# A two-layer transformer pipeline on one core: rows kept in three homes, first rows loaded twice, second layer's normalised rows in their own buffers

**Trace summary.** One profiled execution on the slowest core, in us unless ns is written; L12 is line 12 of the kernel. 1 busy time (PEld: TensorE's weight loads), 2 busy tenths in 40 slices (PEclk: granted clock), 3 DMA queues, 4 the chain that ended last, 5 costly groups with the idle time before them and its releaser, 6 DMA issues.

```text
span 2030.2 us, 32312 instructions
## 1 busy us (share of the span) xinstructions
PE 1891.0 (93%) x11186; PEld 1251.1 (62%) x11186; DVE 1418.2 (70%) x2458; ACT 1063.1 (52%) x1661; POOL 961.6 (47%) x1054
## 2 busy tenths in 40 slices
PE   4969899999999999999999999999999999999997
PEld 3857566665656667565666756666665666656532
DVE  9546676777667777666776767677776767776674
ACT  2332454646555564645655455564655546465566
POOL 4454445454453544536355443635535454544551
PEclk7989999999999999999999999999999999999999
DMA  3001001101010010101101010110101011010110
GB/s 118 1 11 42 33 32 36 38 30 40 32 51 33 31 40 31 39 33 43 38 22 50 31 43 33 39 38 26 46 30 48 32 35 39 29 41 31 42 55 32
DMA packets 60049, 75.71 MB, mean 37 GB/s; under 512 B 14065, under 2 KB 34544, under 8 KB 59888
## 3 DMA queue, kind: packets, MB, share of 16 engines
q1 hardware_dynamic: 58096, 71.55, 10.2%
q10 hardware_dynamic: 768, 1.05, 0.2%
q0 software_dynamic: 1024, 1.05, 0.2%
HBM read 13.83 MB, written 8.39 MB: 11 GB/s over the span
## 4 chain that ended last, share of the span: by engine, by line
PE 71%; DVE 8%; ACT 4%; issue 3%; POOL 1%; SPq 1%; ACTq 0%; DMA 0%; POOLq 0%; DVEq 0%
PE dense L367 11%; PE dense L368 9%; PE dense L369 9%; PE max L797 8%; PE pv L827 6%; PE dense L719 5%; DVE negm L1346 5%; PE exp L811 4%; PE dense L744 4%; PE dense L749 4%; PE dense L782 2%; PE dense L737 2%; ACT pe_buf L1066 2%; DVE xnT L1159 2%; PE pv L849 2%
## 5 line engine op out<-in xcount | busy, mean ns | idle before, releaser
L1346 DVE TENSOR_REDUCE negm<-max 128x2 f32<-128x1024 f32 x485 | 592.6, 1222 | 244.5 <-PE max L797 242.4
L1066 ACT ACTIVATE pe_buf<-exp 128x1024 f32<-128x1024 f32 x477 | 489.6, 1026 | 412.1 <-PE exp L811 402.1
L797 PE MATMUL max<-KS,QS 48*128 48x512 f32 x970 | 233.8, 478 | 28.8 <-DVE negm L1346 21.8
L827 PE MATMUL pv<-pe_buf,V 128*17 128x512 f32 x1952 | 256.8, 598 | 0.9 <-ACT pe_buf L1066 0.8
L811 PE MATMUL exp<-QS,KS 50*128 50x512 f32 x954 | 205.8, 426 | 7.6 <-ACT pe_buf L1066 7.6
L1403 POOL TENSOR_TENSOR hv<-hv,rcp 128x704 f32<-128x704 f32 x64 | 88.9, 1389 | 257.3 <-DVE rcp L1136 257.3
L797 PEld LDWEIGHTS max<-KS,QS 48*128 48x128 f32 x970 | 91.2, 184 | 175.6 <-issue 80.7
L367 PE MATMUL dense<-Wgu,qT 128*128 128x352 f32 x512 | 182.2, 356 | 1.1 <-DVE x L1199 1.1
L1407 POOL TENSOR_TENSOR hv<-hv,hc 128x704 f32<-128x704 f32 (+1 forms) x80 | 131.9, 1648 | 89.0 <-DVE hc L1145 89.0
L369 PE MATMUL dense<-Wgu,qT 128*128 128x352 f32 x512 | 165.2, 323 | 0.0
L368 PE MATMUL dense<-Wgu,qT 128*128 128x352 f32 x512 | 165.1, 323 | 0.0
(11 more groups left out here) (232 smaller groups left out, 4104.1 us busy)
## 6 DMA issues: line engine op xcount, KB each, us to landing
QS<-parts SPq DMA_DIRECT2D x768, 32.0 KB
KS<-parts SPq DMA_DIRECT2D x736, 32.0 KB
x<-in_L_attn_x SPq DMA_DIRECT2D x16, 512.0 KB, 4.0
out<-y SPq DMA_DIRECT2D x16, 512.0 KB, 3.1
QS<-nmT ACTq DMA_DIRECT2D x128, 8.0 KB
KS<-parts POOLq DMA_DIRECT2D x32, 32.0 KB, 2.3
y<-in_L_attn_W_qkv SPq DMA_DIRECT2D x1, 768.0 KB, 7.7
pq<-in_L_ffn_w_down SPq DMA_DIRECT2D x1, 704.0 KB, 8.5
```

The lines of the kernel that those rows point to most:

```text
L797: last = nc.tensor.matmul(pair_bank[:, a, :], QS[r:r + KDATA, j, t * P:(t + 1) * P], KS[r:r + KDATA, j, :], start=True, stop=True)
L827: last = nc.tensor.matmul(into[q:q + D + 1, :], V1[:, par, m, h, :], pe_buf[:, v % NE, :], start=(m == 0), stop=(m == T - 1))
L1066: nc.scalar.activation(pe_buf[:, s:s + 2, :], pair_bank[:, :, :], ACT.Exp, scale=D ** -0.5).then_inc(exp_done, 1)
L1346: nc.vector.tensor_reduce(negm[:, g % 2, t, a:a + 2], pair_bank[:, :, :], AX.X, ALU.max, negate=True)\
```

**Starting point.**

- median of 3 runs: 2031.87 us (2031.41 to 2033.71)
- profiled execution: 2032.03 us, span 2030.2 us
- TensorE busy: 1891.0 us (93%)
- VectorE busy: 1418.2 us (70%)
- ScalarE busy: 1063.1 us (52%)
- GpSimd busy: 961.6 us (47%)
- granted TensorE clock, mean: 0.986

**Task.**

```python
x = L0_attn_x                                     # (16, 512, 256) float32
xn = layernorm(x)
x = x + attention1head(xn, W_qkv) + fp4_ffn(xn, w_gate, w_up, w_down)
xn = layernorm(x)
x = x + attention16heads_rope(xn, Wq, Wk, Wv) + soft_tree_ffn(xn, Wq_f, routers, leaf_values, Wout_w, Wout_b)
# fp4_ffn: rows, weights and silu(g)*u are quantised to FP4 in blocks of 16, then multiplied
# soft_tree_ffn: sigmoid gates of 8 levels -> products give 256 leaf weights -> leaf_values -> Wout
```

**Modification.**

`x` and `y` give way to `rows`, three homes of which batch b holds number b % 3 from load to store; `bias` adds in place. A new step `load_xn` loads the first rows of batches 1 to 15 also into `xn`, where they are normalised in place; the load into the home waits for the store of batch b-3. The second layer's normalised rows go to `xn1`, a part of `pq`, and their transposes to `qT`. The rotation's scratch moves from `v0` to `PT` and to a part of `hv`, whose padding is now cleared twice per batch. The banks are taken in turn through all batches instead of anew in each. Places, delays, and the positions at which the maxima come after the exponentials are set anew, and `keep_clock` issues 3 and 3 matmuls instead of 5 and 4.

```diff
 DENSE = {
-    -8: [("ln0_stats", 0)], -3: [("ln0_apply", 0), ("load", 0)],
-    0: [("qx_scale", 0), ("qx_amax", 0), ("xnT", 0), ("qx_magic", 0), ("xnT", 1)], 2: [("v0", 0)], 4: [("q0", 0)],
-    5: [("q0", 1), ("v0", 1)], 7: [("S0", 0)], 9: [("S0", 1)], 10: [("S0", 2)], 11: [("PT", 0), ("S0", 3)],
+    -46: [("load_xn", 0)], -7: [("ln0_stats", 0)], -3: [("ln0_apply", 0)], -1: [("load", 0)],
+    0: [("qx_scale", 0), ("qx_amax", 0), ("qx_magic", 0), ("xnT", 0)], 1: [("xnT", 1)], 2: [("v0", 0)],
+    4: [("q0", 0)], 5: [("q0", 1)], 6: [("v0", 1), ("S0", 0)], 8: [("S0", 1)], 10: [("S0", 2)],
...
-    44: [("D_half", 3)], 45: [("D", 3), ("ln1_stats", 3)], 46: [("ln1_apply", 3), ("xn1T", 0)],
-    47: [("xn1T", 1), ("bias", 0), ("QK", 0), ("QK", 1)], 49: [("gate", 0)], 53: [("gate", 1)],
+    45: [("D_half", 3), ("D", 3), ("ln1_stats", 3)], 46: [("bias", 0), ("ln1_apply", 3), ("xn1T", 0)],
+    47: [("xn1T", 1), ("QK", 0), ("QK", 1)], 49: [("gate", 0)], 52: [("gate", 1)],
...
 LATER = {
...
-        ("ln1_apply", 2): 4, ("ln1_stats", 2): 2, ("out", 0): 1, ("out", 1): 3, ("q0", 0): 1, ("qx_magic", 0): 4,
-        ("qx_scale", 0): 3, ("u", 2): 2, ("xn1T", 0): 1},
+        ("out", 1): 3, ("qx_magic", 0): 5, ("qx_scale", 0): 3, ("u", 2): 2, ("u", 3): 1, ("xn1T", 0): 1,
+        ("xnT", 0): 1},
...
-OFF_STACK = (2, 7, 16, 35)
-OFF_SPLIT = (29, 53, 65, 80)
+OFF_STACK = (2, 11, 16, 41)
+OFF_SPLIT = (35, 53, 66, 81)
 OFF_NM = (37, 54, 69, 85)
-OFF_FIN = (59, 76, 92, 109)
-OFF_STORE = 93
+OFF_FIN = (59, 76, 92, 108)
+OFF_STORE = 90
-MAX_LAST = (3, 8, 13, 21, 24, 25, 31, 33, 36, 37, 41, 44, 45, 46, 47, 49, 51, 53, 56, 58, 60, 63)
+MAX_LAST = (1, 8, 12, 13, 15, 16, 17, 20, 21, 23, 24, 25, 32, 39, 41, 44, 46, 48, 56, 57, 58, 60, 61, 63)
...
+def after(eng, sems, b, name, i):
+    if b >= 0:
+        k, n = PLACE[b, name, i]
+        eng.wait_ge(sems[k], n)
...
-        x = sb("x", [P, T, C])
-        y = sb("y", [P, 2, T, C])
+        rows = sb("rows", [P, 3, T, C])
...
-        rtmp = v0[:, :, :].rearrange("p t c -> p (t c)").rearrange("p (q n) -> p q n", q=2)
+        xn1 = pq[:, 2:4, :].rearrange("p q n -> p (q n)").rearrange("p (t c) -> p t c", t=T)
+        rtmp = [PT[:, :, :].rearrange("p m n -> p (m n)"), hv[:, :, :].rearrange("p a n -> p (a n)")[:, T * LEAVES:T * LEAVES + SEQ]]
...
+        def row(b):
+            return rows[:, b % 3, :, :]
+        def normed(b, L):
+            return xn if L == 0 and b > 0 else row(b)
...
+                        if step == "load_xn":
+                            after(sp, filled, b - 1, "xnT", 1)
+                            wait_apart(sp, passed[0], (qx["norm"], b - 1, 1, 1),
+                                       (xn_loaded, b - 1, 16, 0))
+                            sp.dma_start(xn[:, :, :], x_view[b]).then_inc(xn_loaded, 16)
                         if step == "load":
-                            wait_apart(sp, passed[0], (biased, b - 1, 1, 1),
+                            wait_apart(sp, passed[0], (wfilled, 0, 0, len(PREP)),
+                                       (y_stored, b - 3, 16, 32),
                                        (x_loaded, b, 16, 0))
-                            sp.dma_start(x[:, :, :], x_view[b]).then_inc(x_loaded, 16)
+                            sp.dma_start(row(b), x_view[b]).then_inc(x_loaded, 16)
...
                     if (step, i) == ("xn1T", 0):
-                        keep_clock(o, 5)
+                        keep_clock(o, 3)
...
-                        keep_clock(o, 4)
+                        keep_clock(o, 3)
...
-                nc.scalar.activation(xn[:, t, :], x[:, t, :], ACT.Identity, bias=shift[:, L, t:t + 1],
+                nc.scalar.activation((xn, xn1)[L][:, t, :], normed(b, L)[:, t, :], ACT.Identity, bias=shift[:, L, t:t + 1],
...
-                        elif t == 0:
-                            nc.vector.memset(hv[:, 0, FF:FB * P], 0.0)
+                        else:
+                            if t == 1:
+                                wait_for(dve, rope_k, b - 1, 6, 3)
+                            nc.vector.memset(hv[:, t, FF:FB * P], 0.0)
...
-                    wait_for(pool, y_stored, b - 2, 16, 32)
-                    nc.gpsimd.tensor_tensor(y[:, par, :, :], x[:, :, :], bias[:, :].unsqueeze(1).to_broadcast([P, T, C]),
+                    nc.gpsimd.tensor_tensor(row(b), row(b), bias[:, :].unsqueeze(1).to_broadcast([P, T, C]),
                                             ALU.add).then_inc(biased, 1)
```

More of the change, by code:

```diff
@@ L76 @@
 LATER = {
[4 rows of a table removed]
-        ("h_scale", 3): 1, ("leaf", 3): 1, ("leaf", 4): 1, ("leaf", 5): 1, ("ln0_apply", 0): 4, ("ln1_apply", 1): 8,
-        ("ln1_apply", 2): 4, ("ln1_stats", 2): 2, ("out", 0): 1, ("out", 1): 3, ("q0", 0): 1, ("qx_magic", 0): 4,
-        ("qx_scale", 0): 3, ("u", 2): 2, ("xn1T", 0): 1},
-    "gpsimd": {("bias", 0): 5, ("h_magic", 0): 3, ("h_magic", 1): 1, ("h_magic", 2): 5, ("h_magic", 3): 1,
-        ("h_scale", 0): 2, ("h_scale", 1): 2, ("h_scale", 3): 3, ("ln0_stats", 0): 1, ("ln1_stats", 1): 3,
-        ("ln1_stats", 3): 3, ("qx_magic", 0): 8, ("qx_scale", 0): 5, ("rope_q", 0): 1},
+    "scalar": {("PT", 3): 1, ("QK", 3): 1, ("S0", 0): 3, ("S0", 1): 2, ("S0", 2): 1, ("V1", 1): 3, ("g", 2): 2,
+        ("hT", 2): 1, ("leafT", 1): 1, ("ln1_apply", 0): 7, ("ln1_apply", 1): 4, ("ln1_apply", 2): 5,
+        ("part0", 0): 2},
+    "vector": {("D", 1): 1, ("D", 2): 4, ("PV0", 0): 2, ("PV0", 1): 1, ("PV0", 2): 3, ("S0", 0): 1, ("g", 2): 1,
+        ("g", 3): 1, ("g", 5): 2, ("g", 6): 1, ("hT", 0): 4, ("hT", 1): 4, ("hT", 2): 2, ("hT", 3): 3,
+        ("h_amax", 3): 1, ("h_magic", 2): 3, ("h_scale", 3): 1, ("leaf", 3): 1, ("leaf", 4): 1, ("leaf", 5): 1,
+        ("ln1_apply", 1): 8, ("ln1_apply", 2): 4, ("ln1_stats", 0): 1, ("ln1_stats", 2): 3, ("out", 0): 1,
+        ("out", 1): 3, ("qx_magic", 0): 5, ("qx_scale", 0): 3, ("u", 2): 2, ("u", 3): 1, ("xn1T", 0): 1,
+        ("xnT", 0): 1},
+    "gpsimd": {("bias", 0): 5, ("h_magic", 0): 1, ("h_magic", 1): 1, ("h_magic", 2): 7, ("h_magic", 3): 3,
+        ("h_scale", 0): 2, ("h_scale", 3): 2, ("ln1_stats", 1): 3, ("ln1_stats", 2): 5, ("ln1_stats", 3): 3,
+        ("qx_magic", 0): 10, ("qx_scale", 0): 5, ("rope_q", 0): 1},
 }
@@ L118, with steps @@
 NBANK = 3
-BANK, FILL_NO, ACT_NO = {}, {}, {}
-FILLS, ACT_FIRSTS = [0] * NBANK, [0] * NBANK
[L121 to L130, removed]
+EARLY = ("load_xn", "load", "ln0_stats", "ln0_apply", "qx_amax", "qx_scale")
+FIRST = -1
+def steps(chain, p, par, pos, dense, lead):
+    if p == FIRST and pos == 0:
+        for at in sorted(chain):
+            for step, i in chain[at] if at < 0 else ():
+                if step not in EARLY:
+                    yield 0, 0, step, i
+    if dense:
+        for step, i in chain.get(pos, ()):
+            yield p + 1, (par + 1) % 2, step, i
+    if lead:
+        for step, i in chain.get(pos - POSITIONS, ()):
+            yield p + 2, par, step, i
+PLACE, ACT_PLACE = {}, {}
+FILLS, ACT_FIRSTS = [0] * NBANK, [0] * NBANK
+for _p in range(FIRST, NBATCH - 1):
+    for _pos in range(POSITIONS):
+        for _b, _, _step, _i in steps(DENSE, _p, 0, _pos, True, _p + 2 < NBATCH):
+            for _name, _readers in FILLINGS.get(_step, ()):
+                _k = len(PLACE) % NBANK
+                FILLS[_k] += 1
+                PLACE[_b, _name, _i] = _k, FILLS[_k]
+                if _readers == "AV":
+                    ACT_FIRSTS[_k] += 1
+                    ACT_PLACE[_b, _name, _i] = _k, ACT_FIRSTS[_k]
+def after(eng, sems, b, name, i):
+    if b >= 0:
+        k, n = PLACE[b, name, i]
+        eng.wait_ge(sems[k], n)
 def max_pair_of(k):
@@ L304, in program @@
         read = [sem(f"read{i}") for i in range(NBANK)]
-        x_loaded, y_stored = sem("x_loaded"), sem("y_stored")
+        x_loaded, xn_loaded, y_stored = sem("x_loaded"), sem("xn_loaded"), sem("y_stored")
         ln_stats = [sem("ln0_stats"), sem("ln1_stats")]
@@ L344, in program @@
         gu_q = gu_v.rearrange("p (g c) -> p g c", c=C)
-        y_f = y[:, :, :, :].rearrange("p a t c -> p (a t c)")
+        y_f = rows[:, 1:3, :, :].rearrange("p a t c -> p (a t c)")
         att_raw = y_f.rearrange("p (w e c) -> p w e c", w=4, e=2)
@@ L441, in rope_even @@
             for w in (2 * i, 2 * i + 1):
-                wait_for(eng, read[BANK["QK", w]], b, FILLS[BANK["QK", w]], FILL_NO["QK", w])
+                after(eng, read, b, "QK", w)
             wait_for(eng, part1, b - 1, 4, 4)
-            wait_for(eng, filled[BANK["PV0", T - 1]], b, FILLS[BANK["PV0", T - 1]], FILL_NO["PV0", T - 1])
+            after(eng, filled, b, "PV0", T - 1)
             ops.tensor_tensor(ebuf[:, i, :], even, cos[:, :], ALU.mult).then_inc(turned_by, 1)
-            ops.tensor_tensor(rtmp[:, i, :], odd, sin[:, :], ALU.mult).then_inc(turned_by, 1)
+            ops.tensor_tensor(rtmp[i], odd, sin[:, :], ALU.mult).then_inc(turned_by, 1)
             wait_for(eng, turned_by, b, 6, 2)
```

(113 more changed lines are left out.)

42 lines of the change are left out of this document (18 added, 24 removed), and 18 rows, old and new, of tables (DENSE, LATER).

**After the run.** About level: a run takes 0.17% less time than it did.

| | before | after |
|---|---|---|
| median of 20 runs each | 2033.01 us (2031.26 to 2034.63) | 2029.61 us (2027.84 to 2030.86) |
| ratio after / before | | 0.9983, 95% interval 0.9976 to 0.9989 |
| span of the profiled execution | 2030.2 us | 2028.4 us |
| time of one batch in the steady part | 119.99 us | 119.78 us |

What follows compares the result with a forecast made beforehand. The prediction took TensorE to bound the kernel. About 0.7 us from the earlier load and 0.3 us from fewer fillers made 1.0 us a batch, times 14, 14 us less: 2018 us, range 1996 to 2040.

Steps and rivals of the forecast that it cites:

- TensorE bounds the kernel, and at most 4.4 us a batch is idle: Whole kernel: TensorE is busy 115.59 us of a steady 120 us, so any new order could win at most 4.4 us a batch.
- 0.4 us of wait ahead of the transposes of the normalised rows falls: Batch's start: loading the first rows 43 positions earlier takes load and statistics off the chain, credited with 0.4 us a batch.
- Half of the 0.7 us ahead of the products with Wv falls: Batch's start: the same earlier load was credited with half of TensorE's 0.7 us idle before the Wv products.
- A third of the removed fillers' 0.87 us is won: TensorE: three of nine filler matmuls go, 0.87 us; partly they turn into waiting, so 0.3 us a batch was counted.
- The new order of the maxima counts for nothing: Order of maxima, carrying 1.6 us of idle, is set anew; no gain was counted for it.
- The products with Wv could wait 1.5 us more: Batch's start: later remainders and second transpose add 1.5 us wait a batch, ending near 2039 us; chance of slower 0.23.
- The added load has room: Per batch, one more 512 KB load, for which the DMA engines, at busy share 0.11, were said to have room.
- the 1.0 us a batch in the sum: Per batch: about 0.7 us from the earlier load plus 0.3 us from removed fillers; times 14, 14 us less.

**Why the prediction was wrong.**

The main cause of the measured 3.4 us: two of the newly set places shorten two waits of TensorE on VectorE. VectorE now reads tile 3 of the first layer's attention out of PSUM one position (a 64th of a batch's time) earlier, so the products with w_gate behind the transposes of h, the activations of the first layer's feed-forward branch, get their bank in time, and what follows comes 0.15 us sooner. And at position 36 the second layer's pass for the row maxima now precedes the one for the exponentials, so VectorE has reduced the maxima earlier, TensorE can transpose them earlier, and what follows comes 0.07 us sooner. With just these two places put back, the time of a batch went from 119.78 to 119.95 us, of 119.99 before the change, so they carry 0.17 of the 0.21 us; what carries the other 0.04 was not found. Fourteen batches at 0.21 us are 2.9 us, which lies within the interval of the measured gain, 2.2 to 4.9 us.

The prediction was 2018 us, 14 us less, and the kernel came to 2029.61 us. That it is faster, as forecast, was luck: none of the terms that were counted came true. Point by point:

- *TensorE bounds the kernel, and at most 4.4 us a batch is idle.* This held: it is busy 114.86 of 120 us after the change, at a granted clock of 1.00.
- *0.4 us of wait ahead of the transposes of the normalised rows falls, because load and statistics leave the chain at the batch's start.* This step failed. The row of the profile that it was read from sums the transposes of both layers, which one source line issues. The 0.4 us stood ahead of the second layer's transposes, 32 us before the first layer's, which had their rows 1.4 us early already. The earlier load could not touch it, and with fewer fillers (the matmuls of `keep_clock`) ahead of it the wait grew to 0.9 us. Nor did the statistics move: the load is issued 30 us earlier, and they start 7.88 us ahead of the first layer's transposes before and 7.87 us after.
- *Half of the 0.7 us ahead of the products with Wv falls for the same reason.* This failed as well. The wait is 0.69 us after the change, and 0.7 us with the load put 29 positions later, at 119.79 us a batch. Most of it is set by VectorE's order: it takes the maxima for quantising ahead of the remainders, the second part of the transposed rows, which the products need. The prediction had the row with this chain before it and still credited the load, which stands nowhere in that chain. Moving the maxima behind the remainders cut the wait to 0.20 us, yet the batch won only 0.12 us, because a later wait on VectorE took 0.39 us back.
- *A third of the removed fillers' 0.87 us is won.* Nothing was. The prediction named the reason itself: the chain from the last result of the first layer's feed-forward branch to the split of the transposed rows is not shortened. It should have followed it to the end: these fillers stand inside TensorE's wait for that chain. Put back, they left the batch at 119.75 us, against 119.78 us without them.
- *The new order of the maxima counts for nothing.* One position of it carried 0.07 us, and 0.15 us come from a delay on VectorE that the prediction did not look at.
- *The products with Wv could wait 1.5 us more, as the remainders stand one position later.* They did not: the wait is 0.69 us, of 0.70 before. In both kernels VectorE takes the maxima and then the remainders, so the one position changed nothing.
- *The added load has room.* This held; the DMA engines' busy share rose from 0.11 to 0.12 and no wait of TensorE followed.

So of the 1.0 us a batch in the sum, no part came as it was written; 0.17 us came from places that were given nothing or passed over. What the three buffers for the rows, or the banks taken in turn through all batches, give by themselves was not tried.

The Trainium skill (Perfetto Trace Analysis, Optimization Strategy) advises to find the gaps on the bounding engine and what ends them. This case shows how far that carries: it found the 0.69 us, but closing most of that gap won 0.12 us, since the work moved out of its way stood before the next gap.

**What to carry to other kernels.**

Before crediting a change with a wait, find that very instruction in the timeline, and check that what the change moves stands in the chain ahead of it: a group's wait can belong to another stage that shares the line, and the instruction named as releaser may be late only because of what its engine does just before it. Filler work that stands inside a wait cost nothing here, and its removal gave nothing. In a schedule that keeps its bounding engine 96% busy, look at the reads that free its buffers, also where the table of idle times shows none: setting the starts of the same instructions of two kernels side by side shows them. And expect that a wait removed by reordering another engine's work returns in part at that engine's next hand-over; here 0.39 of 0.49 us did.

**What the runs showed of the hardware.**

The granted clock in the first batches differs between profiled executions without following the fillers. In the changed kernel the first batch's products with Wqk ran at the lower of the two clock levels (1.2 GHz): the profile gives 125.3 to 130 us a granted clock of 0.50. The products come in threes (L394 to L396), and the first of each three started 1.28 us apart, 0.43 us for one product:

```profile
126.75 0.63 PE L394 MATMUL dense<-qT,Wqk 128*128 128x512 f32 x1
...
128.03 0.63 PE L394 MATMUL dense<-qT,Wqk 128*128 128x512 f32 x1
```

With VectorE's read and the order at position 36 put back as before, and the same three and three fillers just ahead, they ran at the higher level (2.4 GHz), at a granted clock of 1.00 in that stretch and 0.23 us apart:

```profile
126.35 0.40 PE L394 MATMUL dense<-qT,Wqk 128*128 128x512 f32 x1
...
127.04 0.40 PE L394 MATMUL dense<-qT,Wqk 128*128 128x512 f32 x1
```

TensorE had been busy 8.7 of the 15 us before 125 us in the first kernel and 8.2 us in the second. Between the six profiled executions, each of another kernel, the first pass for exponentials started at 216.9 to 219.2 us. The same kernel varies too: over the 20 executions of the changed kernel the mean granted clock was 0.984 to 0.987, and the three executions at 0.987 took 2027.84 to 2028.62 us, the nine at 0.984 and 0.985 took 2029.12 to 2030.86 us. So a difference of a microsecond or two in one span says little about these kernels. The time of a batch, read far from the start, is the better measure: it was 119.78 and 119.79 us in two kernels that differ only in the place of one load. The Trainium skill (TensorE: Matmul & The Clock Gate, Part 1) calls the number of matmuls that run at the lower clock from a kernel's start "run-variable" for the same kernel. The rows above lie 125 us from the start, and only the means over a whole execution are of the same kernel, so what moves the clock here was not settled.
